# One wait for both pairs of score buffers, and the causal mask added to the scores by TensorE, in a transformer layer on one Trainium2 core

## The chip, the cores and the metric

The kernel runs on one core of a Trainium2 chip. A core has a matrix engine (PE, with its weight loads shown apart as PEld), VectorE (DVE), ScalarE (ACT), GpSimd (POOL) and SyncE (SP); each runs its own instruction stream, and streams meet only at semaphores. Matmul results go to PSUM, here 8 banks of 128 partitions x 512 float32 values; all else lives in SBUF. The metric is the device time of one execution in microseconds. Three runs of the kernel before gave 1663.66, 1669.65 and 1674.46 us; the median is 1669.65 us.

## The reference

One layer over x of 2 x 2048 tokens x 256 channels: attention with a residual, then a mixture-of-experts block with a residual. The part that the change touches is the attention, with 16 query heads on 4 key/value heads of width 16, each head split into two halves of width 8 that run as two separate attentions:

```python
q1, q2 = q[..., :half], q[..., half:]        # likewise k1, k2, v1, v2
scale = 1.0 / math.sqrt(half)
mask = jnp.tril(jnp.ones((seqlen, seqlen), dtype=bool))[None, None]
# _causal_attn, for each half:
s = jnp.einsum('bhqd,bhkd->bhqk', q, k) * scale
s = jnp.where(mask, s, jnp.finfo(s.dtype).min)
p = jax.nn.softmax(s, axis=-1)
return jnp.einsum('bhqk,bhkd->bhqd', p, v)
# then
y = jnp.concatenate([a1 - lp * a2, a1 + lp * a2], axis=-1)
```

So there are 2 x 4 x 2 = 16 causal attentions, each over 2048 positions and for the 4 query heads that share a key head.

## The kernel before, in words

`layer` calls `project` (layer norm, projections, rotation), `attend`, `finish` (output projection, second norm), `route`, `experts` and `combine`, each a block of its own that ends before the next begins. Only `attend` changes.

`attend` takes the 16 attentions as steps: a run `n` (batch and key head) has two steps, `h` = 0 and 1. Run 0 stands in the code by itself; runs 1 to 7 are a hardware loop on every engine (L649, L761 and others). Scores are computed with the keys on the partitions and 512 queries in the free dimension. A step goes over four query blocks `J` of 512; block `J` needs the key tiles 0 to 4J+3 of 128 keys. The list `units` (L407) cuts this into 3, 7, 11 and 15 units, 36 in all. A full unit is one key tile against all 512 queries, for the 4 heads. The last three units of every `J` hold the four key tiles on the diagonal, of which the parts above it are not computed: one of 512 queries, one of 384 + 128 (two key tiles side by side), one of 256. In what follows these are units A, B and C, and the three together are a block. There are 4 blocks in a step and 64 in all. In the first 128 columns of each diagonal tile half of the values lie above the diagonal and must be masked.

A unit has two pairs of heads (PAIRS = 2). The scores of a pair fill two PSUM banks; there are S_BUFS = 3 such buffers, so pair u uses the buffer of pair u-3. PE's matmul of one head's scores (L696) has 32 contraction rows; the four heads sit on four different groups of 32 rows (TILE_ROWS), 32x128 in the array. ACT turns a pair's two banks into probabilities with one exponential (L547), into one of P_BUFS = 6 buffers in SBUF. PE then multiplies values by probabilities (L719), a float32 matmul of 128 rows x 32 columns, one group of 32 columns for each of the four heads, and accumulates over the key tiles in PSUM. When a `J` is through, DVE copies the accumulator out (L600), PE turns it (L728, 128x128 weights and 36 columns), and DVE normalises it.

The order of the work is written out by hand. PE's stream is: scores of unit t (L683), then values of unit t-2 (LAG = 2, L708), and `turn` four units after a `J` ends. Inside `scores`, PE waits before each pair for the exponential of three pairs ago (L688). ACT takes the pairs in order, each after `s_rdy` of its pair (L546).

Masking before: PE leaves the scores unmasked; on the diagonal the exponential may overflow or be of any size, and DVE's `cut` (L586) takes the minimum of each 128x128 square of probabilities and a constant `cap` (0 above the diagonal, the largest float32 below it), in L594, two heads at a time, 8 instructions for a block. `values` on a diagonal unit waits for `cut_rdy` (L715).

There are two versions of the whole attention in PE's code: `bounded` False subtracts a row maximum first; it is chosen when the gains are large. With these inputs the gains are within the limit, so the other version runs (`all_runs(bounded=True)`), in which the scores carry no maximum.

Of the kernel before, what the change touches and what calls it, by code (L numbers as in the profile page):

```python
# [27 lines left out]
P = 128  # L28
# [352 lines left out]
def attend(nc, w, V, Y, psum, q_parts, k_parts, first_rows, background):  # L381
# [10 lines left out]
    with ExitStack() as ctx:  # L392
# [21 lines left out]
        MAXES = REP * QT  # L414
        chunks = [(m, c) for m in range(MAXES) for c in range(m % QT // BT + 1)]
        CHUNKS = len(chunks)
        diagonal = [t for t, (J, tiles) in enumerate(units) if tiles[0] >= J * BT]
        assert UNITS * PAIRS % S_BUFS == 0 and UNITS * PAIRS % P_BUFS == 0
        C_BUFS = 2 * S_BUFS

# [11 lines left out]
        useful = sb("a_useful", [P, REP * SUMS])  # L432
        identb = sb("a_identb", [P, P], BF16)
        mask = sb("a_mask", [P, P], BF16)
        cap = sb("a_cap", [P, P])
        lam = sb("a_lam", [P, BATCH, HEADS])
        gain = sb("a_gain", [P, HEADS])
        gain_max = sb("a_gain_max", [P, 1])
# [27 lines left out]
        mx_rdy, mx_used, max_step = sem("a_mx_rdy"), sem("a_mx_used"), sem("a_max_step")  # L466
        mp_rdy, mt_rdy, mt_sb = sem("a_mp_rdy"), sem("a_mt_rdy"), sem("a_mt_sb")
        s_rdy, exp_rdy, av_done = sem("a_s_rdy"), sem("a_exp_rdy"), sem("a_av_done")
        cut_rdy = sem("a_cut_rdy")
        ot_rdy, tm_rdy, tm_used = sem("a_ot_rdy"), sem("a_tm_rdy"), sem("a_tm_used")  # L470
        dve_step = sem("a_dve_step")
        ROWS_IN = REP * (PARTS + 1) * 16
# [1 line left out]
        V4 = V[:].rearrange("p (t n c) -> p t n c", n=2 * KV_HEADS, c=VC)  # L474
        maxt = psum[0:MAXES, 0, 0:PARTS * P].rearrange("m (a q) -> m a q", a=PARTS)

        early = ((gain[:], w["q_gain"].partition_broadcast(P)), (cap[:], w["cap"]))
        consts = ((useful[:], w["useful"]), (identb[:], w["identb"]), (mask[:], w["mask"]), (ident[:], w["ident"]),
                  (lam[:, 0, :], w["lam"].partition_broadcast(P)), (lam[:, 1, :], w["lam"].partition_broadcast(P)))
        EARLY, CONSTS = len(early), len(consts)  # L480
# [74 lines left out]
        def _(dve):  # L555
# [27 lines left out]
                nc.vector.tensor_tensor(maxpart[:, 1, :], negmax[:], maxpart[:, 0, :].bitcast(F32),  # L583
                                        ALU.subtract).then_inc(mp_rdy, 1)

            def cut(step, t):  # L586

                J, tiles = units[t]
                for g in range(PAIRS):
                    u = t * PAIRS + g  # L590
                    dve.wait_ge(exp_rdy, step * (UNITS * PAIRS) + u + 1 + S_BUFS)
                    for i, lo, at in spans(J, tiles)[0]:
                        square = probs[:, u % P_BUFS, :, at:at + P]
                        last = nc.vector.tensor_tensor(square, square, cap[:, None, :].to_broadcast([P, 2, P]),  # L594
                                                       ALU.min)
                last.then_inc(cut_rdy, 1)

            def copy_out(step, J):
                dve.wait_ge(av_done, step * UNITS + last_unit[J] + LAG + 2)
                nc.vector.tensor_copy(outT[:, J % 2, :], psum[:, ACC + J % 2, :]).then_inc(ot_rdy, 1)  # L600
# [28 lines left out]
            def run(n, first_run):  # L629
                for h in range(2):  # L630
                    step = n * 2 + h
                    if first_run and h == 1:
                        dve.wait_ge(const_in, 16 * CONSTS)
                    with dve.If(within < 1):
                        find_maxima(step)

                    for t in range(UNITS):
                        if t in diagonal:
                            cut(step, t)
                        if t == 0 and not (first_run and h == 0):  # L640
                            copy_out(step - 1, NQ - 1)
                        if t == LAG and not (first_run and h == 0):
                            normalise(n if h else n - 1, 1 - h, NQ - 1)
                        if t in last_unit[:NQ - 1]:
                            copy_out(step, last_unit.index(t))
                            normalise(n, h, last_unit.index(t))
# [8 lines left out]
        def _(pe):  # L655
# [27 lines left out]
            def scores(step, h, t, bounded):  # L683

                J, tiles = units[t]
                for g in range(PAIRS):
                    u = t * PAIRS + g
                    pe.wait_ge(exp_rdy, step * (UNITS * PAIRS) + u + 1)  # L688
                    for e in range(2):
                        out = psum[:, (u % S_BUFS) * 2 + e, :]  # L690
                        for i, lo, at in spans(J, tiles)[0]:
                            masked = i >= J * BT and not bounded
                            final = i == tiles[-1]

                            rows, queries = TILE_ROWS[g * 2 + e], slice(J * BLK + lo, (J + 1) * BLK)
                            last = nc.tensor.matmul(out[:, at:at + BLK - lo], krows[h][rows, i * P:(i + 1) * P],  # L696
                                                    qrows[h][rows, queries], start=(at == 0),
                                                    stop=final and bounded, skip_group_check=True)
                            if not bounded:
                                rows = MAX_ROWS[g * 2 + e]  # L700
                                last = nc.tensor.matmul(out[:, at:at + BLK - lo], ones[rows, :], mrows[rows, queries],
                                                        start=False, stop=final and not masked, skip_group_check=True)
                            if masked:
                                last = nc.tensor.matmul(out[:, at:at + P], mask[:], identb[:], start=False, stop=final,
                                                        skip_group_check=True)
                    last.then_inc(s_rdy, 1)

            def values(step, h, t):  # L708

                J, tiles = units[t]  # L710
                if tiles[0] == 0:
                    pe.wait_ge(tm_used, step * NQ + J + 1)
                pe.wait_ge(exp_rdy, step * (UNITS * PAIRS) + t * PAIRS + PAIRS + S_BUFS)
                if t in diagonal:
                    pe.wait_ge(cut_rdy, step * len(diagonal) + diagonal.index(t) + 1)  # L715
                for i, lo, at in spans(J, tiles)[0]:
                    for head in range(REP):
                        u = t * PAIRS + head // 2
                        last = nc.tensor.matmul(psum[head * VC:(head + 1) * VC, ACC + J % 2, lo:BLK],  # L719
                                                vals[h][:, i, :], probs[:, u % P_BUFS, head % 2, at:at + BLK - lo],  # L720
                                                start=(i == 0), stop=(t == last_unit[J]))
                last.then_inc(av_done, 1)
# [12 lines left out]
            def run(n, first_run, bounded):  # L735
                for h in range(2):
# [4 lines left out]
                    pe.wait_ge(vals_rdy, step + 1)  # L741
                    for t in range(UNITS):
                        scores(step, h, t, bounded)
                        if bounded and first_run and h == 0 and t == LAG:
                            pe.wait_ge(const_in, 16 * CONSTS)

                        if t >= LAG:
                            values(step, h, t - LAG)
                        elif not (first_run and h == 0):
                            values(step - 1, 1 - h, UNITS + t - LAG)  # L750
                        if t == TURN - 1 and not (first_run and h == 0):
                            turn(step - 1, 1 - h, NQ - 1)
                        for J in range(NQ - 1):
                            if t == last_unit[J] + TURN:
                                turn(step, h, J)

            def all_runs(bounded):
                if not bounded:
                    pe.wait_ge(const_in, 16 * CONSTS)
                run(0, True, bounded)  # L760
                with pe.Fori(1, RUNS) as n:  # L761
                    run(n, False, bounded)
# [874 lines left out]
```

## Time and profile before

| | |
|---|---|
| median of 3 runs | 1669.65 us (1663.66 to 1674.46) |
| the profiled execution's own time | 1671.72 us |
| its span from the first to the last instruction | 1670.0 us |
| mean granted TensorE clock | 0.919 of full speed |
| the stretch of `attend` looked at | 186 to 1283 us |
| in it: PE, ACT and DVE busy | 1049.82, 1015.92 and 288.30 us |

The profile comes from one execution. Starts are microseconds from its first instruction, engines are named as above, and L547 is line 547 of the kernel before. A row of a group of instructions gives the operation, what it writes and reads, the shape of the array that it uses (128*32 is 128 rows and 32 columns), the shape of its moving operand, its count, its busy time and mean length, and the idle time before it with the work that ended it. Matmuls are pipelined and their ends are modelled, so the length of a matmul is more than the time after which the next can start; the distance between two starts is the safer reading. The granted clock of TensorE is 1.00 at 2.4 GHz and 0.50 at 1.2 GHz.

### The profile page before, as it was taken

The numbers are of one execution on the slowest core, as the hardware profiler recorded it, in microseconds if no ns is written. First come the engines' busy times: TensorE is split into PE (matmuls) and PEld (weight loads), VectorE is DVE, ScalarE is ACT, GpSimd is POOL, SyncE is SP. The second block draws the span as 40 slices with busy tenths as digits, with TensorE's granted clock in tenths as the row PEclk, the third lists the DMA queues.
The fourth block names the chain that finished last, engine by engine and source line by source line (L and its number), as shares of the span: only waits on it lengthen the run. The fifth ranks groups of instructions, "written<-read, shape, count | busy, mean of one in ns | idle before, by whom it ended". The sixth has DMA issues, their size and how long they took to land. (4 is left out here: it accounts for less than half of the span.)

```text
span 1670.0 us, 31267 instructions
## 1 busy us (share of the span) xinstructions
PE 1461.3 (87%) x10271; PEld 689.0 (41%) x10272; DVE 634.5 (38%) x1677; ACT 1241.8 (74%) x1540; POOL 189.6 (11%) x193
## 2 busy tenths in 40 slices
PE   5563599999999999999999999999998956899897
PEld 2331233333333333333333333333333855788654
DVE  4774213223132231322322213222132569566466
ACT  2442599899998989989999998997997530588510
POOL 2211000000000000000000000000000000455475
PEclk8886699899998989999999999997999975799999
DMA  4263803113031130311303303023000420355544
GB/s 126 83 155 115 228 1 52 29 24 52 3 51 33 20 53 1 52 28 26 52 3 52 51 1 53 11 42 53 2 2 22 138 98 12 100 160 159 117 137 138
DMA packets 56084, 105.86 MB, mean 63 GB/s; under 512 B 14688, under 2 KB 38752, under 8 KB 51680
## 3 DMA queue, kind: packets, MB, share of 16 engines
q1 hardware_dynamic: 40832, 72.24, 19.7%
q0 software_dynamic: 9232, 30.17, 6.3%
q10 hardware_dynamic: 5840, 1.30, 0.5%
q8 instruction: 83, 1.36, 0.4%
q14 instruction: 97, 0.79, 0.2%
HBM read 72.22 MB, written 31.46 MB: 62 GB/s over the span
## 5 line engine op out<-in xcount | busy, mean ns | idle before, releaser
L547 ACT ACTIVATE a_probs<-psum 128x1024 f32<-128x1024 f32 (+1 forms) x1152 | 1015.3, 1033 | 80.2 <-PE psum L696 75.8
L719 PE MATMUL psum<-a_probs,a_vals 128*32 128x512 f32 (+3 forms) x5120 | 609.5, 559 | 9.9 <-DVE a_probs L594 8.1
L594 DVE TENSOR_TENSOR a_probs<-a_probs,a_cap 128x256 f32<-128x256 f32 x512 | 192.0, 421 | 506.4 <-ACT a_probs L547 499.0
L696 PE MATMUL psum<-first_qrows,first_krows 32*128 32x512 f32 (+3 forms) x1280 | 230.7, 475 | 53.2 <-issue 42.8
L696 PE MATMUL psum<-a_qrows,a_krows 32*128 32x512 f32 (+3 forms) x1280 | 223.5, 453 | 10.3 <-ACT a_probs L547 9.1
L696 PEld LDWEIGHTS psum<-first_qrows,first_krows 32*128 32x128 f32 x1280 | 105.4, 193 | 289.1 <-ACT a_probs L547 204.2
L696 PEld LDWEIGHTS psum<-a_qrows,a_krows 32*128 32x128 f32 x1280 | 100.8, 183 | 237.7 <-ACT a_probs L547 205.0
L719 PEld LDWEIGHTS psum<-a_probs,a_vals 128*32 128x32 f32 x5120 | 110.0, 110 | 173.1 <-issue 119.4
L1269 ACT COPY work<-W 128x770 f32 x80 | 66.7, 834 | 81.4 <-DVEq L1297 62.1
L504 POOL COPY a_vals<-V 128x512 f32 (+1 forms) x16 | 9.8, 614 | 977.1 <-PE psum L728 959.8
L608 DVE RECIPROCAL a_inv<-psum 128x16 f32<-128x16 f32 x64 | 16.5, 258 | 243.6 <-PE psum L728 243.6
L1352 PE MATMUL psum<-e_xsT,work 128*128 128x128 f32 x640 | 88.9, 283 | 0.4 <-ACT work L1270 0.2
L1259 POOL DMA_INDIRECT work<-xn_rows,token x80 | 75.8, 947 | 118.3 <-POOLq L992 64.1
L728 PEld LDWEIGHTS psum<-a_useful,a_outT 128*128 128x128 f32 x512 | 64.4, 197 | 46.8 <-issue 45.5
L1352 PEld LDWEIGHTS psum<-e_xsT,work 128*128 128x128 f32 x640 | 79.3, 195 | 4.6 <-issue 2.1
L728 PE MATMUL psum<-a_useful,a_outT 128*128 128x36 f32 x512 | 71.7, 288 | 0.8 <-DVE a_outT L600 0.8
L600 DVE COPY a_outT<-psum 128x512 f32<-128x512 f32 x64 | 44.1, 690 | 65.6 <-PE psum L719 64.9
L352 PE MATMUL psum<-p_wt,p_xnT 128*128 128x448 f32 x128 | 62.6, 652 | 7.4 <-DVE V L286 6.3
L1431 ACT ACTIVATE c_act<-psum,W 128x512 f32<-128x512 f32 x16 | 11.0, 687 | 76.3 <-PE psum L1485 76.3
L1485 PE MATMUL psum<-XT,W 128*128 (+1 forms) x128 | 60.0, 614 | 3.0 <-DVEq L1440 3.0
L363 PE MATMUL psum<-p_ident,p_f 128*128 128x128 f32 (+1 forms) x96 | 17.4, 332 | 46.8 <-DVE p_outq L307 42.4
L1317 DVE TENSOR_TENSOR work<-psum,work 128x256 f32<-128x256 f32 x80 | 34.0, 425 | 47.7 <-PE psum L1361 47.7
(150 smaller groups left out, 1111.3 us busy)
## 6 DMA issues: line engine op xcount, KB each, us to landing
sorted_y<-work SPq DMA_DIRECT2D x80, 128.0 KB, 1.7
q_parts<-p_outq SPq DMA_DIRECT2D x32, 256.0 KB
first_qrows<-q_parts SPq DMA_DIRECT2D x64, 128.0 KB, 6.1
first_krows<-k_parts SPq DMA_DIRECT2D x32, 256.0 KB, 7.3
a_qrows<-q_parts SPq DMA_DIRECT2D x64, 128.0 KB, 6.7
a_krows<-k_parts SPq DMA_DIRECT2D x32, 256.0 KB, 8.2
W<-experts POOLq DMA_DIRECT2D x1, 6930.0 KB, 22.5
Y<-x SPq DMA_DIRECT2D x8, 512.0 KB, 3.9
```

Of the source, the lines that this page charges most:

```text
L352: last = nc.tensor.matmul(pj[:, t, 0:COLS], xnT[:, c, t * P:(t + 1) * P], wt[:, c, :], start=(c == 0), stop=(c == DC - 1))
L547: nc.scalar.activation(probs[:, u % P_BUFS, :, 0:N], psum[:, s * 2:s * 2 + 2, 0:N], ACT.Exp, scale=SCALE).then_inc(exp_rdy, 1)
L594: last = nc.vector.tensor_tensor(square, square, cap[:, None, :].to_broadcast([P, 2, P]), ALU.min)
L600: nc.vector.tensor_copy(outT[:, J % 2, :], psum[:, ACC + J % 2, :]).then_inc(ot_rdy, 1)
L696: last = nc.tensor.matmul(out[:, at:at + BLK - lo], krows[h][rows, i * P:(i + 1) * P], qrows[h][rows, queries], start=(at == 0), stop=fina ...
L719: last = nc.tensor.matmul(psum[head * VC:(head + 1) * VC, ACC + J % 2, lo:BLK], vals[h][:, i, :], probs[:, u % P_BUFS, head % 2, at:at + B ...
L728: last = nc.tensor.matmul(psum[:, ACC + J % 2, q * REP * SUMS:(q + 1) * REP * SUMS], outT[:, J % 2, q * P:(q + 1) * P], useful[:], start=( ...
L1259: nc.gpsimd.indirect_dma_start(xs[:, t % RING, :], None, xn_rows, bass.IndirectOffsetOnAxis(ap=token[:, t:t + 1], axis=0)).then_inc(x_in[t ...
L1269: nc.scalar.copy(wt[:, r, 0:EW], W[:, bass.ds(e, 1), :])
L1317: nc.vector.tensor_tensor(ys[:, r, :], psum[:, 4 + s, 0:DIM], wt[:, r, EW:EW + DIM], ALU.add).then_inc(ys_rdy, 1)
L1352: last = nc.tensor.matmul(psum[:, 2 + s, m * ET:(m + 1) * ET], wt[:, r, a:a + INTER], xsT[:, s, c, :], start=(m == 0 and c == 0), stop=(c ...
L1485: last = nc.tensor.matmul(psum[:, 2 + 2 * s + m, :], W[:, EXPERTS + s, a:a + INTER], XT[:, c, bass.ds(j * BLK, BLK)], start=(c == 0), stop ...
```

## The change

`scores` waits once for a unit, for the exponential of the unit before's first pair, and then issues the matmuls of all four heads. The wait of a first pair is thereby one exponential later than before; that of a second pair is as before. On a diagonal tile each head's score matmul is followed by a second matmul that adds a constant to its first 128 columns (a bfloat16 mask of -1e30 above the diagonal as weights, 128 rows, and a bfloat16 identity of 128 columns as the moving operand). There are 16 such matmuls in a block, 64 in a step and 1,024 in all. DVE's `cut`, the semaphore, the constant `cap` and its load are gone, and `values` no longer waits for DVE. The wait for the constants stands at PE's start.

The core of the diff:

```diff
-        early = ((gain[:], w["q_gain"].partition_broadcast(P)), (cap[:], w["cap"]))
+        early = ((gain[:], w["q_gain"].partition_broadcast(P)),)
...
-            def cut(step, t):
-
-                J, tiles = units[t]
-                for g in range(PAIRS):
-                    u = t * PAIRS + g
-                    dve.wait_ge(exp_rdy, step * (UNITS * PAIRS) + u + 1 + S_BUFS)
-                    for i, lo, at in spans(J, tiles)[0]:
-                        square = probs[:, u % P_BUFS, :, at:at + P]
-                        last = nc.vector.tensor_tensor(square, square, cap[:, None, :].to_broadcast([P, 2, P]),
-                                                       ALU.min)
-                last.then_inc(cut_rdy, 1)
...
-                        if t in diagonal:
-                            cut(step, t)
...
                 J, tiles = units[t]
+                pe.wait_ge(exp_rdy, step * (UNITS * PAIRS) + t * PAIRS + PAIRS)
                 for g in range(PAIRS):
                     u = t * PAIRS + g
-                    pe.wait_ge(exp_rdy, step * (UNITS * PAIRS) + u + 1)
                     for e in range(2):
                         out = psum[:, (u % S_BUFS) * 2 + e, :]
                         for i, lo, at in spans(J, tiles)[0]:
-                            masked = i >= J * BT and not bounded
+                            masked = i >= J * BT
...
-                                                    stop=final and bounded, skip_group_check=True)
+                                                    stop=final and bounded and not masked, skip_group_check=True)
...
                             if masked:
                                 last = nc.tensor.matmul(out[:, at:at + P], mask[:], identb[:], start=False, stop=final,
                                                         skip_group_check=True)
...
-                if t in diagonal:
-                    pe.wait_ge(cut_rdy, step * len(diagonal) + diagonal.index(t) + 1)
...
-                        if bounded and first_run and h == 0 and t == LAG:
-                            pe.wait_ge(const_in, 16 * CONSTS)
-
...
-                if not bounded:
-                    pe.wait_ge(const_in, 16 * CONSTS)
+                pe.wait_ge(const_in, 16 * CONSTS)
```

In PE's stream the place to look at is the start of a step inside the loop, where units A, B and C of `J` = 0 stand. The names are PE's own: `psum<-first_qrows,first_krows` is one head's scores, `psum<-a_probs,a_vals` is values times probabilities, and the last number is the count. Before, units A and B:

```order
L688 ISA
L696 MATMUL psum<-first_qrows,first_krows 128x512 x2
L688 REGISTER_ALU
L696 MATMUL psum<-first_qrows,first_krows 128x512 x2
L713 ISA
L715 ISA
L719 MATMUL psum<-a_probs,a_vals 32x384 x4
L719 MATMUL psum<-a_probs,a_vals 32x128 x4
L688 REGISTER_ALU
L696 MATMUL psum<-first_qrows,first_krows 128x384
L696 MATMUL psum<-first_qrows,first_krows 128x128
```

And in the changed kernel, the same place (L679 is the score matmul there, L687 the mask, L700 the values):

```order
L669 ISA
L679 MATMUL psum<-first_qrows,first_krows 128x512
L687 MATMUL psum<-a_identb,a_mask 128x128
L679 MATMUL psum<-first_qrows,first_krows 128x512
L687 MATMUL psum<-a_identb,a_mask 128x128
L679 MATMUL psum<-first_qrows,first_krows 128x512
L687 MATMUL psum<-a_identb,a_mask 128x128
L679 MATMUL psum<-first_qrows,first_krows 128x512
L687 MATMUL psum<-a_identb,a_mask 128x128
L696 ISA
L700 MATMUL psum<-a_probs,a_vals 32x384 x4
L700 MATMUL psum<-a_probs,a_vals 32x128 x4
```

What was two groups of two score matmuls, each behind its wait (L688), is one group of four score matmuls behind one wait (L669), and between any two of them stands a mask matmul that uses all 128 rows of the array. In unit B each head has two score matmuls and two mask matmuls, so 16 matmuls stand in a row there. In a full unit the changed kernel has one row for all four heads, with nothing between them:

```order
L669 REGISTER_ALU
L679 MATMUL psum<-first_qrows,first_krows 128x512 x4
L696 REGISTER_ALU
L700 MATMUL psum<-a_probs,a_vals 32x384 x4
L700 MATMUL psum<-a_probs,a_vals 32x128 x4
```

Here only the second wait is gone; the order of the matmuls is that of before.

## Rows read from the trace of the kernel before

**Rows 1.** The page: span, busy time of PE, and granted TensorE clock in 40 slices.

```profile
span 1670.0 us, 31267 instructions
PE 1461.3 (87%) x10271; PEld 689.0 (41%) x10272; DVE 634.5 (38%) x1677; ACT 1241.8 (74%) x1540; POOL 189.6 (11%) x193
PEclk8886699899998989999999999997999975799999
```

**Rows 2.** The page's costliest groups: busy us, mean ns, idle us before and its releaser.

```profile
L547 ACT ACTIVATE a_probs<-psum 128x1024 f32<-128x1024 f32 (+1 forms) x1152 | 1015.3, 1033 | 80.2 <-PE psum L696 75.8
L594 DVE TENSOR_TENSOR a_probs<-a_probs,a_cap 128x256 f32<-128x256 f32 x512 | 192.0, 421 | 506.4 <-ACT a_probs L547 499.0
L696 PE MATMUL psum<-a_qrows,a_krows 32*128 32x512 f32 (+3 forms) x1280 | 223.5, 453 | 10.3 <-ACT a_probs L547 9.1
```

**Rows 3.** Waits in 186 to 1283 us: total us, times, longest us.

```profile
ACT a_probs L547 <- PE psum L696: 75.8, 88, 3.7
PEld psum L719 <- DVE a_probs L594: 26.4, 63, 1.2
```

**Rows 4.** Timeline of ACT, runs of exponentials: start us, us, count, idle before.

```profile
735.75 4.75 ACT L547 ACTIVATE a_probs<-psum 128x1024 f32<-128x1024 f32 x6 [3.70 <-PE psum L696]
742.50 1.94 ACT L547 ACTIVATE a_probs<-psum 128x1024 f32<-128x1024 f32 x2 [2.00 <-PE psum L696]
...
763.61 19.53 ACT L547 ACTIVATE a_probs<-psum 128x1024 f32<-128x1024 f32 x22 [0.28 <-PE psum L696]
```

**Rows 5.** Timeline of PE and ACT around one block, granted clock 1.00.

```profile
769.77 0.91 PE L696 MATMUL psum<-first_qrows,first_krows 32*128 32x512 f32 x4
...
775.15 0.60 PE L696 MATMUL psum<-first_qrows,first_krows 32*128 32x512 f32 x4
...
777.77 0.49 PE L696 MATMUL psum<-first_qrows,first_krows 32*128 32x512 f32 x2
...
782.87 0.51 PE L696 MATMUL psum<-first_qrows,first_krows 32*128 32x512 f32 x4
...
783.31 1.06 PE L719 MATMUL psum<-a_probs,a_vals 128*32 128x512 f32 x8
783.41 1.94 ACT L547 ACTIVATE a_probs<-psum 128x1024 f32<-128x1024 f32 x2 [0.28 <-PE psum L696]
...
784.30 0.68 PE L696 MATMUL psum<-first_qrows,first_krows 32*128 32x512 f32 x4
...
804.92 0.38 PE L696 MATMUL psum<-a_qrows,a_krows 32*128 32x256 f32 x2
```

**Rows 6.** Bfloat16 matmul and weight loads of `route`, by form: busy us, mean ns.

```profile
L1200 PE MATMUL psum<-r_chosen,r_ones 128*128 128x128 bf16 x1 | 0.2, 219 | 0.0
L1193 PEld LDWEIGHTS psum<-r_chosen,r_ones 128*128 128x128 bf16 x32 | 0.9, 104 | 21.9 <-issue 21.9
```

**Rows 7.** Stretches: length, busy PE, PEld, DVE, ACT, POOL; granted clock, DMA share, GB/s.

```profile
320.00:323.20 3.20, 1.99 (x20) 0.67 (x16) 2.08 (x6) 2.62 (x4) 0.00 (x0) 1.00 0.01 3
323.20:333.40 10.20, 9.85 (x60) 4.01 (x60) 3.19 (x10) 6.18 (x7) 0.62 (x1) 0.50 0.63 103
...
1145.80:1163.00 17.20, 16.34 (x97) 6.11 (x93) 5.28 (x15) 11.66 (x14) 0.62 (x1) 0.50 0.45 77
...
1407.80:1422.30 14.50, 14.50 (x69) 14.50 (x69) 14.50 (x69) 0.00 (x0) 0.00 (x0) 0.50 0.00 0
```

**Rows 8.** Timeline of PE at granted clock 0.50.

```profile
1149.61 1.94 PE L719 MATMUL psum<-a_probs,a_vals 128*32 128x512 f32 x8 [0.86 <-DVE a_probs L594]
...
1151.48 0.80 PE L696 MATMUL psum<-first_qrows,first_krows 32*128 32x512 f32 x4
...
1152.21 1.94 PE L719 MATMUL psum<-a_probs,a_vals 128*32 128x384 f32 x16
```

**Rows 9.** Timeline at the start of `attend`: constants issued, first matmuls.

```profile
169.43 0.94 ACTq L522 DMA_DIRECT2D a_lam<-lam  x2
...
184.47 1.22 PE L696 MATMUL psum<-first_qrows,first_krows 32*128 32x512 f32 x8 [25.86 <-issue]
```

More of the change, by code:

```diff
@@ L416, in attend @@
         CHUNKS = len(chunks)
-        diagonal = [t for t, (J, tiles) in enumerate(units) if tiles[0] >= J * BT]
         assert UNITS * PAIRS % S_BUFS == 0 and UNITS * PAIRS % P_BUFS == 0
@@ L434, in attend @@
         mask = sb("a_mask", [P, P], BF16)
-        cap = sb("a_cap", [P, P])
         lam = sb("a_lam", [P, BATCH, HEADS])
@@ L468, in attend @@
         s_rdy, exp_rdy, av_done = sem("a_s_rdy"), sem("a_exp_rdy"), sem("a_av_done")
-        cut_rdy = sem("a_cut_rdy")
         ot_rdy, tm_rdy, tm_used = sem("a_ot_rdy"), sem("a_tm_rdy"), sem("a_tm_used")
```

## The prediction

> **What bounds the kernel now.** I read the page first: PE is busy for 87% of the span [rows 1], but so it is drawn whenever matmuls are under way, so busy time decides little. The groups say more: the exponentials take 1015.3 us in a stretch of 1097 us, with 80.2 us of idle time before them, nearly all ended by PE's scores [rows 2, 3]. The timeline of ACT shows where that idle time is: 22 exponentials without a gap, 0.28 us at a turn, and 3.70 and 2.00 us where a run begins [rows 4]. So **ACT sets the pace of attention**, about 0.89 us for an exponential (19.53 / 22), 1.8 us a unit, and PE is just fast enough. Third, the timeline of PE around a block [rows 5]: scores, values, scores, values. The scores of unit A start at 769.77 us and those of the first unit behind the block at 775.15 us: **a block takes 5.38 us now**.
>
> **What a matmul takes of PE's time.** Four heads' scores, one on each group of rows, take 0.51 us, two take 0.49 us [rows 5]: the row groups work side by side as long as nothing else stands between them. Where the shape of the array changes, from 32*128 to 128*32, the values start 0.44 us after the scores (782.87 to 783.31 us), while 512 columns at 2.4 GHz are only 0.21 us; and the scores start 0.99 us after the values (to 784.30 us) [rows 5]. So at a change of shape the next matmul seems to wait until the last is through, its weight load included. I call this time a slot: a record's length less 0.06 us. A slot of 512 columns is 0.44 us whether one head or four are in it. With 256 columns the record is 0.11 us shorter (0.38 against 0.49 us) [rows 5], so the slots of 384, 256 and 128 columns are 0.385, 0.33 and 0.275 us.
>
> **The change part by part.**
>
> *One wait for four score matmuls.* A full unit loses one wait. Scores that start at 782.87 us let ACT start at 783.41 us, 0.54 us later [rows 5]; the wait now ends with the exponential before last, so one exponential, 0.89 us, still runs meanwhile. It covers the 0.54 us, with 0.35 us to spare. PE saves up to 0.4 us a unit, but ACT sets the pace: worth nothing here. In a diagonal unit that cover is too short (two heads with their masks come to 1.26 us, below).
>
> *DVE's cut goes.* 512 instructions, 192.0 us of DVE [rows 2], on an engine that idles. On the path lies what others waited: 26.4 us of PE's weight loads [rows 3] and part of ACT's 80.2 us. Of those, six starts of a run keep their 3.7 us (22 us; the row at 735.75 us and five like it, nothing here changes them) and 48 turns keep 0.28 us (13 us) [rows 4]. The other 45 us stood at block after block and can go: **-45 us**. What is late next there is PE itself.
>
> *The constants.* Their last load is issued by 170.4 us; PE's first scores start at 184.47 us [rows 9], so the earlier wait has 14 us of cover: zero. Without the cover it would cost some microseconds once. One 64 KB load less is as little.
>
> *The mask matmuls.* 1,024 of them, 16 in a block, each between two score matmuls of another array shape (128*128 against 32*128). No row shows that neighbourhood; I price it by the slots. A bfloat16 matmul of 128 columns has a record of 219 ns, and its weight loads follow one another in 27 ns (0.9 us for 32) [rows 6]: 0.219 + 0.027 - 0.06 = **0.19 us a slot**. Bounds: below, 0.05 us, its 128 columns alone at 2.4 GHz, if shapes overlap; above 0.26 us, if its weights load as slowly as float32 ones. I take 0.19 us, since its own type is nearest. With every head now in a slot of its own, a block at full clock is:
> - A: 4 x (0.44 + 0.19) = 2.5 us
> - B: 4 x (0.385 + 0.19 + 0.275 + 0.19) = 4.2 us
> - C: 4 x (0.33 + 0.19) = 2.1 us
> - three values: 3 x 0.99 = 3.0 us
>
> That is 11.7 us against 5.38, and ACT, which has under 5 us of work in a block, waits: +6.3 us x 64 = **+406 us**.
>
> The Trainium skill (TensorEngine Tiling (Array Packing), Key Properties) speaks against this change: switching the tiling mode drains the engine. The 0.44 us between scores and values agree; if the rule did not hold for masks, the sum would be that of the third case below.
>
> *The clock.* In attention it falls where PE is interrupted: PE busy 1.99 of 3.20 us, and then 10.2 us at 0.50; elsewhere 17.2 us at 0.50 although PE counts as busy for 16.34 of them; and in `route` 14.5 us at 0.50 with PE and PEld both busy throughout, on short matmuls behind weight loads [rows 7]. So a row of matmuls that counts as busy need not bring the clock back. In a masked block the columns move for 0.21 + 0.05 of 0.63 us in A and less in B, on a quarter of the rows most of that time; I expect the clock to fall in most blocks. Slots at 1.2 GHz: scores 0.73 us, values 1.87 us [rows 8]; fewer columns go at 0.21 us per 256 (0.62, 0.52, 0.41 us); for the mask I add 0.05 us for its columns and 0.04 us for the rest: 0.28 us. Block: A 4.0, B 6.4, C 3.2, values 5.6, together 19.2 us, which is +13.8. Full units at that clock need 0.73 + 1.87 = 2.60 us against 1.84 for ACT, +0.76 each.
>
> How much at which rate is my choice: half of each block, +10.1 us; then, as the clock came back after 10 to 17 us before [rows 7], four full units at the low rate (3.0 us) behind three blocks of four, +2.3 us a block. 12.4 x 64 = **+794 us**.
>
> **Sum.** 1671.72 (the profiled execution's time; 0.1% over the median of 1669.65) - 45 + 794 = 2421, say **2420 us**.
>
> **The cases.**
>
> 1. *Drained and clocked down*, as above: 0.62. With a quarter or three quarters of the block at 1.2 GHz the sum moves by about 120 us either way, with the full units by some more: 2270 to 2600 us. If the clock never came back, 64 x 13.8 + 384 full units x 0.76 - 45 gives 2801 us.
>
> 2. *Drained, but the clock holds*: 1671.72 - 45 + 406 = 2033 us; with masks at 0.26 us, 16 x 0.07 x 64 = 72 us more, 2105 us. For it: in a block PE never stands still for long, as it did in the stretch before the fall (1.2 of 3.2 us idle). Against it: the stretch of `route` at 0.50 [rows 7]. Chance 0.20. The Trainium skill (TensorE: Matmul & The Clock Gate, Why this matters for your kernels) lets the clock fall at idle gaps between bursts of matmuls; by that rule this case would be the likely one, and `route`'s 14.5 us speak against it.
>
> 3. *Shapes overlap, weight loads show*: a head's scores take 0.32 us and its mask 0.08. A is 1.6, B 4 x (0.27 + 0.08 + 0.16 + 0.08) = 2.4, C 1.2, values 3.0: 8.2 us, +2.8 a block, 1671.72 - 45 + 179 = 1806 us. Against it the 0.44 us [rows 5]. Chance 0.09.
>
> 4. *Faster*: masks vanish beside the scores, four heads run side by side in diagonal units too, and the 45 us of waits for DVE are won: 1627 us. It decides at 2.4 us of scores and masks in a block (5.38 less 3.0 of values), or 0.15 us for a score with its mask; one score alone has a slot of 0.275 to 0.44 us. Chance 0.06.
>
> 5. *The change does next to nothing*: the gain of 4 and a small part of 3 cancel, 1655 to 1690 us. Chance 0.03.
>
> **How the numbers follow.** The predicted time is case 1's, 2420 us. Cases 1 and 2 hold 0.82, so the range goes from 2020 us, below case 2, to 2600 us, the top of case 1; it leaves out cases 3 to 5 and the clock that never returns. Runs of this kernel spread by 0.6%, so 1% is about what can be told from no change: faster by over 1% is case 4, 0.06; within 1% case 5, 0.03; slower 0.91.
>
> **What would show it.** In the profile after: the starts of mask and score matmuls in a diagonal unit, 0.6 us a head at full clock and about 1.0 at half (if 0.3 or less, case 3 or 4); a block of 12 to 19 us; ACT's idle time before the exponentials, 80.2 us now, at several hundred, ended by PE; the granted clock of attention, if still near 1.00, case 2. Full units should still run at 1.8 us where the clock is 1.00; if they take longer, the joint wait has a price that I set at zero. DVE should have lost 192 us and nobody should notice. Wrong it would be above all if PE can load and stream a mask while the row groups still work.

## The result, and the profile after

Four runs of the changed kernel gave 2323.14 to 2336.54 us, median 2334.45 us, against 1669.66 us before: **1.400 times the time, interval 1.3946 to 1.4053**. The forecast was 2420 us with a range of 2020 to 2600 us. The profiled execution took 2336.54 us. In the comparisons below, runs over 1.5% above the fastest of their kernel are left out, which happened to three runs of one kernel.

The page of the changed kernel (span and PE's row, then the slices of ACT and of the granted clock, then three of its costliest groups) answers to [rows 1, 2]:

```profile
span 2334.5 us, 32192 instructions
PE 2086.6 (89%) x11296; PEld 935.9 (40%) x11296; DVE 445.2 (19%) x1165; ACT 1282.7 (55%) x1540; POOL 189.8 (8%) x193
...
PEclk8867767677777777686868686777878678759999
...
L544 ACT ACTIVATE a_probs<-psum 128x1024 f32<-128x1024 f32 (+1 forms) x1152 | 1056.5, 1000 | 700.0 <-PE psum L687 524.4
...
L679 PE MATMUL psum<-a_qrows,a_krows 32*128 32x512 f32 (+3 forms) x1280 | 383.5, 553 | 44.7 <-ACT a_probs L544 42.6
L687 PE MATMUL psum<-a_identb,a_mask 128*128 128x128 bf16 x1024 | 269.6, 263 | 0.0
```

ACT does nearly the same work (1056.5 us of exponentials against 1015.3), but now it idles 700.0 us before them where it idled 80.2, and 524.4 us of that is ended by L687, the mask. PE went from 87% to 89% of a much longer span and still does not look like an engine that has trouble; the idle time of the engine behind it says that it has. DVE lost 189 us (634.5 to 445.2), and the kernel is no shorter for it.

The windows of `attend` (length; busy time of PE, PEld, DVE, ACT, POOL; granted clock; DMA share; GB/s), whole, then one block at either clock:

```profile
188.00:1944.50 1756.50, 1663.83 (x9174) 621.28 (x9177) 98.86 (x282) 1056.45 (x1152) 8.77 (x15) 0.75 0.12 22
208.18:219.18 11.00, 11.00 (x60) 5.14 (x59) 0.55 (x2) 5.83 (x7) 0.00 (x0) 1.00 0.00 1
287.72:304.95 17.23, 17.23 (x68) 7.18 (x64) 0.69 (x1) 5.29 (x6) 0.00 (x0) 0.50 0.00 0
```

Attention takes 1756.5 us where it took 1097, which is nearly all of the loss (659.5 of 664.8 us). Its mean clock is 0.75, so about half of it (0.25 x 2 x 1756.5 = 880 us) ran at 1.2 GHz. **PE is drawn as busy throughout both blocks, and one of them ran at half the clock from end to end.**

PE's timeline at clock 1.00: unit A, the values behind it and the first heads of unit B; then the first full unit behind the block:

```profile
208.47 0.50 PE L679 MATMUL psum<-first_qrows,first_krows 32*128 32x512 f32 x1
208.89 0.23 PE L687 MATMUL psum<-a_identb,a_mask 128*128 128x128 bf16 x1
209.05 0.49 PE L679 MATMUL psum<-first_qrows,first_krows 32*128 32x512 f32 x1
...
210.66 0.23 PE L687 MATMUL psum<-a_identb,a_mask 128*128 128x128 bf16 x1
210.81 1.06 PE L700 MATMUL psum<-a_probs,a_vals 128*32 128x512 f32 x8
211.81 0.44 PE L679 MATMUL psum<-first_qrows,first_krows 32*128 32x384 f32 x1
212.18 0.23 PE L687 MATMUL psum<-a_identb,a_mask 128*128 128x128 bf16 x1
212.34 0.32 PE L679 MATMUL psum<-first_qrows,first_krows 32*128 32x128 f32 x1
212.59 0.23 PE L687 MATMUL psum<-a_identb,a_mask 128*128 128x128 bf16 x1
212.75 0.44 PE L679 MATMUL psum<-first_qrows,first_krows 32*128 32x384 f32 x1
...
219.46 0.51 PE L679 MATMUL psum<-first_qrows,first_krows 32*128 32x512 f32 x4
```

Read the starts, not the lengths. Score to mask is 0.42 us, mask to next score 0.16 us, so a head of unit A takes 0.58 us; four heads together took 0.44 us before [rows 5]. From the first score of A to the first behind the block it is 10.99 us, against 5.38 us. The Trainium skill (TensorEngine Tiling (Array Packing), Key Properties) has a switch of the tiling mode wait for the engine to drain; this trace agrees, at every one of these neighbours. The same place in another block, at clock 0.50:

```profile
288.01 0.79 PE L679 MATMUL psum<-a_qrows,a_krows 32*128 32x512 f32 x1
288.73 0.29 PE L687 MATMUL psum<-a_identb,a_mask 128*128 128x128 bf16 x1
288.95 0.79 PE L679 MATMUL psum<-a_qrows,a_krows 32*128 32x512 f32 x1
...
305.24 0.80 PE L679 MATMUL psum<-a_qrows,a_krows 32*128 32x512 f32 x4
...
314.25 0.80 PE L679 MATMUL psum<-a_qrows,a_krows 32*128 32x512 f32 x4
```

Here a head takes 0.94 us, and the block 17.23 us. A row of four scores reads 0.80 us at this clock and 0.51 at the other, so the row at 314.25 us, the fourth full unit behind the block, still shows the low one.

### The profile page after: what moved, and what is told of

The parts are those of the page before. It is cut to its first block and busy times, and to the rows that moved or that the text cites. A ratio compares the mean times of both kernels' runs of the same rounds, so it can differ in the third digit from the quotient of the medians.

```text
span 2334.5 us, 32192 instructions
## 1 busy us (share of the span) xinstructions
PE 2086.6 (89%) x11296; PEld 935.9 (40%) x11296; DVE 445.2 (19%) x1165; ACT 1282.7 (55%) x1540; POOL 189.8 (8%) x193
## 5 line engine op out<-in xcount | busy, mean ns | idle before, releaser
L544 ACT ACTIVATE a_probs<-psum 128x1024 f32<-128x1024 f32 (+1 forms) x1152 | 1056.5, 1000 | 700.0 <-PE psum L687 524.4
L700 PE MATMUL psum<-a_probs,a_vals 128*32 128x512 f32 (+3 forms) x5120 | 754.5, 681 | 0.0
L679 PE MATMUL psum<-first_qrows,first_krows 32*128 32x512 f32 (+3 forms) x1280 | 379.3, 547 | 72.2 <-ACT a_probs L544 44.2
L679 PE MATMUL psum<-a_qrows,a_krows 32*128 32x512 f32 (+3 forms) x1280 | 383.5, 553 | 44.7 <-ACT a_probs L544 42.6
L679 PEld LDWEIGHTS psum<-first_qrows,first_krows 32*128 32x128 f32 x1280 | 163.1, 218 | 362.1 <-ACT a_probs L544 219.0
L679 PEld LDWEIGHTS psum<-a_qrows,a_krows 32*128 32x128 f32 x1280 | 164.9, 220 | 342.9 <-ACT a_probs L544 221.7
L687 PE MATMUL psum<-a_identb,a_mask 128*128 128x128 bf16 x1024 | 269.6, 263 | 0.0
L700 PEld LDWEIGHTS psum<-a_probs,a_vals 128*32 128x32 f32 x5120 | 124.2, 125 | 185.0 <-issue 155.2
L687 PEld LDWEIGHTS psum<-a_identb,a_mask 128*128 128x128 bf16 x1024 | 103.2, 101 | 225.0 <-issue 198.0
L352 PE MATMUL psum<-p_wt,p_xnT 128*128 128x448 f32 x128 | 69.0, 708 | 7.4 <-DVE V L286 6.3
```

The lines of the kernel that those rows point to most:

```text
L352: last = nc.tensor.matmul(pj[:, t, 0:COLS], xnT[:, c, t * P:(t + 1) * P], wt[:, c, :], start=(c == 0), stop=(c == DC - 1))
L544: nc.scalar.activation(probs[:, u % P_BUFS, :, 0:N], psum[:, s * 2:s * 2 + 2, 0:N], ACT.Exp, scale=SCALE).then_inc(exp_rdy, 1)
```

## The experiments

Ratios are against runs of the kernel before that were made beside each group of experiments. Their median was 1672.81 us (for the joint wait alone, the masks alone, the changed order and the masks on 32 rows), 1670.68 (grouped by pair, no masks, 512 zeros), 1665.14 (the two with fewer zeros) and 1672.00 (the last three).

**The joint wait alone.** The kernel before, DVE's cut kept, with the new wait.

```diff
+                pe.wait_ge(exp_rdy, step * (UNITS * PAIRS) + t * PAIRS + PAIRS)
                 for g in range(PAIRS):
                     u = t * PAIRS + g
-                    pe.wait_ge(exp_rdy, step * (UNITS * PAIRS) + u + 1)
```

> One wait for a unit's four score matmuls, DVE's cut kept as before. Theory A (the loss lies in the changes of array shape around the masks): the wait costs nothing in full units, since 0.54 us from the start of the scores to ACT fits into an exponential of 0.89 us; 1650 to 1685 us. Theory B (the joint wait itself takes part in the loss, since the first pair starts one exponential later): clearly above 1690 us, and ACT idle before full units.

Measured: 1668.11 us, ratio 0.9989 (0.9965 to 1.0014). PE's row of its page shows what the joint wait does by itself, beside 1461.3 us in [rows 1]; ACT's group stands beside [rows 2]:

```profile
PE 1325.8 (80%) x10272; PEld 602.7 (36%) x10272; DVE 634.9 (38%) x1677; ACT 1242.1 (75%) x1540; POOL 190.0 (11%) x193
...
L547 ACT ACTIVATE a_probs<-psum 128x1024 f32<-128x1024 f32 (+1 forms) x1152 | 1015.7, 1036 | 73.3 <-PE psum L696 69.3
```

Four heads in one row cost PE 136 us less, and the time does not move, since ACT sets the pace. The loss is not in this half of the change.

**The masks alone.** The changed kernel with each pair's own wait; run twice.

```diff
-                pe.wait_ge(exp_rdy, step * (UNITS * PAIRS) + t * PAIRS + PAIRS)
                 for g in range(PAIRS):
                     u = t * PAIRS + g
+                    pe.wait_ge(exp_rdy, step * (UNITS * PAIRS) + u + 1)
```

> Masks on PE between the score matmuls, but each pair with its own wait as before. Theory A: the block is bound by PE's slots, so nearly all of the loss stays: 2290 to 2345 us. Theory B: a good part of the 665 us comes from the joint wait, so 2100 us or less.

Measured: 2282.04 us in one run, 8 us below Theory A's range and far from Theory B's. The masks carry the loss, but not quite all of it: the joint wait, free by itself, seems to cost 52 us beside them. More on that below.

**Only the order of the same matmuls.** All scores of a diagonal unit first, then all its masks. Not one matmul more or fewer.

```diff
-                            if masked:
-                                last = nc.tensor.matmul(out[:, at:at + P], mask[:], identb[:], start=False, stop=final, ...)
-                    last.then_inc(s_rdy, 1)
+                    if tiles[-1] < J * BT:
+                        last.then_inc(s_rdy, 1)
+                if tiles[-1] >= J * BT:
+                    for g in range(PAIRS):
+                        u = t * PAIRS + g
+                        for e in range(2):
+                            for i, lo, at in spans(J, tiles)[0]:
+                                last = nc.tensor.matmul(psum[:, (u % S_BUFS) * 2 + e, at:at + P], mask[:], identb[:], ...)
+                        last.then_inc(s_rdy, 1)
```

> The changed kernel with the same 1,024 mask matmuls, but all score matmuls of a unit first and its masks behind them: two changes of shape around the masks of a unit instead of 8 or 16. Theory A: scores 0.43, masks 0.16 + 3 x 0.06 = 0.33 us in A, 0.55 in B; a block of about 5.4 us as before; 1620 to 1690 us, granted clock of the whole run 0.9 or more. Theory C (the masks cost by their own columns and weight loads, whatever stands next to them): over 2000 us.

Measured: 1687.38 us, ratio 1.0084 (1.0068 to 1.0100). **This is the experiment that decides**: the same 1,024 masks cost 14.6 us in groups and 665 us one by one. Its timeline of PE over one block:

```profile
704.87 0.51 PE L679 MATMUL psum<-a_qrows,a_krows 32*128 32x512 f32 x4 [0.33 <-ACT a_probs L544]
705.32 0.40 PE L693 MATMUL psum<-a_identb,a_mask 128*128 128x128 bf16 x4
705.64 1.06 PE L706 MATMUL psum<-a_probs,a_vals 128*32 128x512 f32 x8
706.71 0.52 PE L679 MATMUL psum<-a_qrows,a_krows 32*128 32x384 f32 x8
707.16 0.62 PE L693 MATMUL psum<-a_identb,a_mask 128*128 128x128 bf16 x8
...
710.36 0.50 PE L679 MATMUL psum<-a_qrows,a_krows 32*128 32x512 f32 x4
```

Eight scores of unit B run side by side in 0.45 us and its eight masks take 0.56 us, 0.07 us each. The block takes 5.49 us.

**The dose.** Grouped by pair, each pair behind its own wait: scores of two heads, their masks, the other two.

```diff
-                            if masked:
-                                last = nc.tensor.matmul(out[:, at:at + P], mask[:], identb[:], start=False, stop=final, ...)
+                    if tiles[-1] >= J * BT:
+                        for e in range(2):
+                            for i, lo, at in spans(J, tiles)[0]:
+                                last = nc.tensor.matmul(psum[:, (u % S_BUFS) * 2 + e, at:at + P], mask[:], identb[:], ...)
```

> Masks grouped behind the scores of each pair, each pair with its own wait: 4 changes of shape around the masks of a unit, against 2 in the grouped version and 8 or 16 in the changed kernel. Theory A: slots of 0.43 + 0.22 us per pair in A, 0.54 + 0.33 in B, 0.31 + 0.22 in C, so a block of 7.0 us; 1740 to 1830 us. Theory C (count of masks alone): 1680 to 1695 us, as grouped by unit.

Measured: 1764.09 us, ratio 1.0557 (1.0502 to 1.0613). From its timeline of PE, unit A and the end of the block:

```profile
702.29 0.50 PE L679 MATMUL psum<-a_qrows,a_krows 32*128 32x512 f32 x2
702.72 0.29 PE L689 MATMUL psum<-a_identb,a_mask 128*128 128x128 bf16 x2
702.94 0.50 PE L679 MATMUL psum<-a_qrows,a_krows 32*128 32x512 f32 x2
703.37 0.29 PE L689 MATMUL psum<-a_identb,a_mask 128*128 128x128 bf16 x2
703.59 1.07 PE L702 MATMUL psum<-a_probs,a_vals 128*32 128x384 f32 x16
...
708.75 0.50 PE L679 MATMUL psum<-a_qrows,a_krows 32*128 32x512 f32 x4
```

Two scores still take one slot of 0.43 us, and each further change of shape begins another. Count the changes in a block: 6 before, 9 in groups by unit, 15 by pair, 35 one by one. The blocks shown, all at full clock, take 5.38, 5.49, 6.46 and 10.99 us.

**No change of shape at all.** Each mask on the 32 rows of its head's own row group. This leaves out three quarters of the mask, so it is a test of time alone.

```diff
-                                last = nc.tensor.matmul(out[:, at:at + P], mask[:], identb[:], start=False, stop=final,
+                                last = nc.tensor.matmul(out[:, at:at + P], mask[TILE_ROWS[g * 2 + e], :],
+                                                        identb[TILE_ROWS[g * 2 + e], :], start=False, stop=final,
```

> The changed kernel with each mask matmul cut to its head's own 32 rows, so that it has the array shape of the scores, 32*128; count, columns, type and place in the stream stay. It adds only a quarter of the mask. Theory A: no change of shape, the heads work side by side again: 1620 to 1700 us. Theory C (a second matmul into the same bank, or its weight load, holds up the next one): over 1900 us.

Measured: 1673.55 us in one run. The masks' row of its page, beside 128\*128 and 269.6 us in the changed kernel:

```profile
L687 PE MATMUL psum<-a_identb,a_mask 32*128 32x128 bf16 x1024 | 63.1, 234 | 0.0
```

As many matmuls, in the same interleaved order, weight loads and accumulation included, and no loss against the kernel before. So it is neither the number of matmuls nor the second write to a bank. Nor is it the change between float32 scores and bfloat16 masks, which goes with the change of shape around the masks in every other run and is still there in this one. A mask on 128 rows also takes the rows that the next score needs; but the next mask, which needs the same rows, follows after 0.07 us (grouped masks, above), and a score after 0.16 us (changed kernel). The rest is the price of the change.

**No masks, no cut.** What taking the work off DVE is worth.

```diff
-                            masked = i >= J * BT
+                            masked = i >= J * BT and not bounded
```

> The changed kernel without any mask: neither PE's mask matmuls nor DVE's cut, so the values above the diagonal are left in. It measures the term of -45 us (PE and ACT waiting for DVE's cut). Theory A, as predicted: 1615 to 1640 us. Theory D (those waits were hidden, or turn into others): 1655 to 1675 us, ACT's idle time near the 80 us of before.

Measured: 1654.82 us, ratio 0.9901 (0.9865 to 0.9936), 16 us: Theory D's time, within 0.2 us, and not Theory A's. That is all there was to win. In its timeline of ACT the start of a run still has its pauses, the first of them about as long as in the kernel before [rows 4], though nobody waits for DVE:

```profile
725.36 1.94 ACT L544 ACTIVATE a_probs<-psum 128x1024 f32<-128x1024 f32 x2 [3.55 <-PE psum L679]
727.89 2.92 ACT L544 ACTIVATE a_probs<-psum 128x1024 f32<-128x1024 f32 x4 [0.59 <-PE psum L679]
732.23 1.94 ACT L544 ACTIVATE a_probs<-psum 128x1024 f32<-128x1024 f32 x2 [1.42 <-PE psum L679]
```

**More work to hold the clock.** Behind each mask a second matmul with the same weights and 512 columns of zeros.

```diff
-                                last = nc.tensor.matmul(out[:, at:at + P], mask[:], identb[:], start=False, stop=final,
+                                last = nc.tensor.matmul(out[:, at:at + P], mask[:], identb[:], start=False, stop=False,
+                                                        skip_group_check=True)
+                                last = nc.tensor.matmul(out, mask[:], zeros[:], start=False, stop=final,
```

> The changed kernel with more work: behind each mask matmul a second one in the same shape, the same weights against 512 columns of zeros, 0.21 us of columns each at full clock, so the sums stay. Theory A (the clock falls in blocks because few columns move there on few rows): the granted clock of attention goes up to 0.95 or more, a block takes about 14.3 us, +8.9 us over before; 2200 to 2300 us, less than the changed kernel in spite of 1,024 more matmuls. Theory E (the clock falls because of the waits at changes of shape, whatever moves): clock as in the changed kernel, the block between 14.3 and 24.9 us; 2550 us or more.

Measured: 2298.74 us in one run, within Theory A's range and 36 us less than the changed kernel, with half a million columns more (1,024 x 512); the last three runs below show how far these 36 us can be trusted. Its window of `attend`, beside 0.75 above, and four rows of PE's timeline at clock 1.00:

```profile
187.00:1911.00 1724.00, 1589.18 (x10087) 555.39 (x10203) 98.94 (x282) 1052.08 (x1152) 8.59 (x14) 0.95 0.12 22
```

```profile
681.39 0.50 PE L681 MATMUL psum<-first_qrows,first_krows 32*128 32x512 f32 x1
681.82 0.23 PE L689 MATMUL psum<-a_identb,a_mask 128*128 128x128 bf16 x1
681.88 0.38 PE L691 MATMUL psum<-a_zeros,a_mask 128*128 128x512 bf16 x1
682.19 0.50 PE L681 MATMUL psum<-first_qrows,first_krows 32*128 32x512 f32 x1
```

About 0.05 x 2 x 1724 = 170 us at the low clock instead of 880. The rows also show the neighbours apart: mask to zeros, the same shape, 0.06 us; zeros to score, another shape, 0.31 us; score to mask 0.43 us. A head takes 0.80 us here instead of 0.58: **some 1,024 x 0.22 = 225 us of work were added, and the higher clock paid for nearly all of them**.

**Fewer zeros.** The same with 256 and with 128 columns.

```diff
-                                last = nc.tensor.matmul(out, mask[:], zeros[:], start=False, stop=final,
+                                last = nc.tensor.matmul(out[:, 0:256], mask[:], zeros[:, 0:256], start=False, stop=final,
```

> As with 512 columns of zeros behind each mask, but 256: 0.11 us each at full clock, so a block of 10.9 to 11.0 + 16 x 0.11 = 12.7 us at full clock. Theory A (columns moved on all rows hold the clock): the low clock in attention stays well under the 890 us of the changed kernel; with few blocks at 1.2 GHz 2150 to 2260 us. If 256 columns are too few to hold it: 2350 us or more. Theory E (waits at changes of shape bring the clock down): 2380 to 2480 us.

> The same with 128 columns of zeros, a block of 11.8 us at full clock. Theory A: somewhere between the changed kernel and the 256 columns, the low clock less than 890 us; 2150 to 2340 us. Theory E: 1,024 x 0.05 to 0.11 us more than the changed kernel, 2380 to 2450 us.

Measured: 2512.44 us with 256 columns, ratio 1.5083 (1.4996 to 1.5171), and 2391.08 us in one run with 128. The window of `attend` with 256:

```profile
187.00:2120.00 1933.00, 1841.33 (x10181) 642.21 (x10180) 98.90 (x282) 1054.21 (x1150) 8.58 (x14) 0.73 0.11 20
```

With 256 columns the clock stays at 0.73, with 128 at 0.76 (that run's window), so they are only work: 178 and 57 us more than the changed kernel. Of the three counts only 512 saw the clock near 1.00. Theory A's ranges failed in both runs; only its second case, 2350 us or more with 256 columns, came true. Theory E held with 128 columns; with 256 its range ended 32 us too low, and with 512 it had failed. What it is in 512 columns that brings the clock back is open.

**What the joint wait costs beside interleaved masks.** In the changed kernel PE stands still for ACT at the joint wait, as the waits of `attend` show (us in total, times, longest):

```profile
PE psum L679 <- ACT a_probs L544: 86.7, 245, 0.8
```

Three runs: the zeros with own waits, the zeros with the joint wait again, and the masks with own waits again. Their edits are those above.

> The kernel with masks and 512 zero columns, but each pair awaited by itself (the joint wait undone). The masked kernel with own waits ran 52 us shorter than the changed kernel (2282 against 2334 us); in the changed kernel PE stands still for ACT for 86.7 us at the joint wait, in that one for 0. Theory L (lead): the joint wait takes from PE the pair by which it enters a block early, at either clock; then the same comes off here, where attention is at 0.95 of the clock: 64 x 0.33 to 0.8 us, that is 20 to 52 us, and 2245 to 2280 us. Theory K (clock): the idle time costs only by letting the clock fall (890 us at the low clock against 780 us); here the clock is held, so the time stays within 10 us of that with the joint wait, 2289 to 2309 us.

> The kernel with masks and 512 zero columns once more, beside the one with own waits, in rounds: 2290 to 2310 us by every theory if the single run before (2298.74 us) stands.

> The changed kernel with each pair's own wait once more, in rounds: 2270 to 2295 us if the single run before (2282.04 us) stands, and the joint wait then costs some 50 us beside interleaved masks; 2320 us or more if that run was by chance, and the joint wait costs nothing there.

Measured: own waits with zeros 2297.58 us (2290.02 to 2301.88), with masks alone 2285.40 us (2262.57 to 2294.71; ratio 1.3656, 1.3566 to 1.3746), so the joint wait costs 49 us by these medians where the single run gave 52. The zeros with the joint wait read 2278.28, 2326.08, 2341.15 and 2370.70 us, at mean granted clocks from 0.930 down to 0.884, and none of the four lies in the 2290 to 2310 us that were expected: the same code, 4% apart, and the clock moves with it, so such kernels can only be compared at one clock. The 36 us that the first run with zeros gained are therefore not settled.

The two runs with zeros and the joint wait at the highest clocks, 2278.28 us at 0.930 and 2298.74 at 0.919, give 1.86 us for 0.001 of clock; at 0.917 that makes 2302 us, and the run with own waits at 0.917 took 2290.02: **12 us at the same clock**. Two runs make a thin line, but the traces show these 12 us directly: from first score to first score the 384 full units take 714.5 us in all with own waits, and 726.5 and 727.1 us in the two runs with the joint wait, nearly all at full clock, while a block at full clock takes 14.0 to 14.5 us with either. They are lost in the units right behind a block; further on a unit takes 1.83 us either way. Masks alone with own waits lie nearly on one line from 2262.57 us at 0.792 to 2294.71 at 0.779; drawn on to the 0.766 to 0.771 of the changed kernel it passes **14 to 19 us** below that kernel's four runs. The remaining 30 to 40 us go with a lower clock (0.766 to 0.771 against 0.777 to 0.792). Neither theory held as stated: Theory K's range contains the time with own waits and zeros, but the lead is worth a little, too, if less than Theory L said. Why the joint wait comes with a lower clock is open.

With own waits the comparison of zeros and none is steadier: 2297.58 against 2285.40 us, 12 us for 225 us of work.

## Why the prediction was right, and where only its sizes were off

**The mechanism was right.** Masks between scores drain the engine (case 1), shown by the order alone: 1.0084 in groups by unit, 1.0557 by pair, 1.400 one by one, and nothing without a change of shape. Case 3, overlapping shapes, would have a head at 0.40 us where the trace has 0.58; cases 4 and 5 fall with it.

**The clock was right as a cause.** Case 2, in which it holds, is excluded by 0.75 in the window; that the clock has its share in the loss is shown by the zeros, 225 us of work for 12 us of time where it held (own waits), 178 us of time for half the columns where it didn't (joint wait). What in the blocks makes the clock fall is not shown. The Trainium skill (TensorE: Matmul & The Clock Gate, Why this matters for your kernels) lets the clock drop at idle gaps between bursts; the block of 17.23 us at 0.50, with PE drawn as busy in all of it, speaks against that as the only way.

**The terms**, predicted and measured, for a block:

| | predicted | measured |
|---|---|---|
| mask's slot at full and half clock | 0.19, 0.28 us | 0.16, 0.22 us |
| head of unit A with its mask, full and half | 0.63, 1.01 us | 0.58, 0.94 us |
| block at full and half clock | 11.7, 19.2 us | 11.0, 17.2 us |
| part of the block's work at the low clock | half, a choice | two thirds |
| mean block | 15.45 us | 15.2 us |

The mean was right by luck, because two errors cancelled: the slots were priced too long (a block by some 7% at full clock and 11% at half), and the clock was low for more of the block than half ((15.2 - 11.0) / (17.2 - 11.0) = 0.68). The 15.2 us are the mean of 62 blocks, all but the first and the last; 3 of them ran wholly at full clock, 15 wholly at half, and 59 ended at half. By these means the two causes can be told apart: with the clock at 1.00 throughout, the blocks would have grown by (11.0 - 5.68) x 64 = 340 us, and the low clock adds (15.2 - 11.0) x 64 = 269.

**Where the 86 us between 2420 and 2334 lie.** In the blocks hardly anything: they were to grow by 646 us less the 45 won from DVE, 601, and grew by (15.2 - 5.68) x 64 = 609 (5.68 us is the mean of the same 62 blocks before; the one shown took 5.38). Attention as a whole grew by 660, so everything else in it grew by 51 us, where 147 were forecast. **That term, the full units at the low clock behind a block, is the one mis-sized.** Its picture does occur: behind the block of 17.23 us the next scores are still at the low rate at 314.25 us, four units on. But 0.72 of the blocks' time was at the low clock, 0.72 x 15.2 x 64 = 700 of the 880 us, which leaves 180 us outside them, under 3 us a block; I had put 7.8 there (three quarters of four units of 2.60 us). I took the way back from two stretches of [rows 7] and applied it to nearly every block.

**DVE's waits: -45 us was too much.** 16 us is what the kernel without masks or cut gained. The step that failed is "the other 45 us stood at block after block and can go": the rest of ACT's idle time ended by PE stays when DVE is out of the way (58.6 us of it in that run, 3.55, 0.59 and 1.42 us at one start of a run alone). I had given the starts 3.7 us each; they hold several pauses each, and in that run those behind the first are ended by PE's scores too, with no wait for DVE left.

**One wait for four matmuls: zero was right, alone.** 0.9989 by itself. The sign that the prediction named shows a price all the same: full units at clock 1.00 average 1.88 us where they took 1.84. With the joint wait alone they take 1.90, and there shorter blocks (5.5 instead of 5.7 us) give most of it back; beside interleaved masks a block at full clock takes 11.0 us with either wait, and the price stays: 12 to 19 us, and some 30 to 40 more by way of the clock. The prediction had looked for it in the diagonal units; it lies in the full units right behind them.

**The constants: zero was right.** PE's first scores start at 184.66 us instead of 184.47.

## What to carry to other kernels

Order matmuls by the shape they take in the array: the same 1,024 small matmuls cost 0.8% of the kernel in rows of four and eight and 40% one by one, because each change waits until the last matmul is through and stops what ran side by side, and because the clock then spent half of attention at 1.2 GHz. Read PE's starts and its granted clock, not its busy share, and judge an engine's slack by the idle time of the engine that waits for it. Before moving work off an engine, run the kernel without that work: here it would have shown 1% as the most that could be won.

## What the runs showed of the hardware that was not expected

- The time did not rise with the work: 256 zero columns behind every mask gave 2512 us at a clock of 0.73 in attention, 512 columns 2299 us at 0.95.
- The masks with 512 zeros and the joint wait are unsteady: 2278 to 2371 us for one code, at 0.930 to 0.884, while four runs of the changed kernel, at 0.766 to 0.771, spread by 0.6%. The cause is open.
- At clock 1.00 a bfloat16 matmul of 128 columns holds up the next one of its own shape for 0.06 to 0.07 us, and a score behind it for 0.16 us.
- Masks on 32 rows of the array, interleaved with the scores of other row groups, cost nothing measurable (1673.55 us in one run).
